# A short clear behind every gather in place of a wait before the third one (preactivation and deformable convolution, 16 images)

## The edit

The wait of the third gather is gone. Behind each gather GpSimd clears a scratch row of 240 f16 elements in all 128 partitions, which nothing reads. There are two sets of four such rows, used in turn by even and odd chunks; before the gathers of a chunk GpSimd waits until the clears up to two chunks back are done (`spaced`).

```diff
@@ -46,6 +46,8 @@
     PER = 4
+    SPACE = 240
+    SPACERS = PER
@@ -81,6 +83,7 @@
+        spacer = sb("spacer", [128, 2 * SPACERS, SPACE], f16)
@@ -135,6 +138,7 @@
+        spaced = sem("spaced")
@@ -356,16 +360,15 @@
                     pool.wait_ge(val_done, count(CHUNKS, t, c - RING + 1))
+                    pool.wait_ge(spaced, count(SPACERS * CHUNKS, t, SPACERS * (c - 1)))
                     pool.sem_inc(pool_passed, 1)
                     for i in range(PER):
-                        if i == 2:
-                            pool.wait_ge(valT_done, count(CHUNKS, t, c - 2))
-                            pool.sem_inc(pool_passed, 1)
                         pool.indirect_dma_start(
                             out=rows[:, (c % RING) * PER + i, :], out_offset=None, in_=tables[u % 2],
                             in_offset=bass.IndirectOffsetOnAxis(
                                 ap=ridx[:, u % 2, half * PER + i, k:k + 1].bitcast(u32), axis=0),
                         ).then_inc(gathered[c % RING][i], 16)
+                        nc.gpsimd.memset(spacer[:, c % 2 * SPACERS + i, :], 0.0).then_inc(spaced, 1)
```

## What the kernel has to compute

```python
    x = x + _L0_conv_ref(_gn(x), L0_conv_W, L0_conv_b)   # grouped 3x3 conv, 8 groups, channels shuffled
    x = x + _L1_conv_ref(_gn(x), ...)

    # in _L1_conv_ref
    out = jax.nn.relu(_bn(_conv1x1(x, conv1_w, conv1_b), ...))       # 512 -> 128 channels
    offset = _conv3x3(out, off_w, off_b)                             # 128 -> 18: (dy, dx) for 9 taps
    out = _deform_conv3x3(out, offset, dconv_w, dconv_b)
    out = _bn(out, ...)
    out = _conv1x1(out, conv2_w, conv2_b)                            # 128 -> 512
    out = jax.nn.relu(_bn(out, ...))

    # in _deform_conv3x3, for each pixel and tap
    val = v00 * wy0 * wx0 + v01 * wy0 * wx1 + v10 * wy1 * wx0 + v11 * wy1 * wx1
    return jnp.einsum('bckhw,ock->bohw', val, w.reshape(Co, C, 9)) + b[None, :, None, None]
```

## Where the time went without the edit

| | |
|---|---|
| time, median of 3 | 2038.15 us (2010.72 to 2044.82) |
| profiled execution: its time, its span | 2036.15 us, 2034.3 us |
| mean granted TensorE clock | 0.914 |
| PE busy | 1661.2 us (82%) |
| DVE busy | 1424.0 us (70%) |
| POOL busy | 1201.7 us (59%) |
| ACT busy | 951.3 us (47%) |
| gathers (queue q0), share of the 16 DMA engines | 51.0% |

### One profiled run, no edit

The page is one execution under the profiler, slowest core; times in us unless marked ns, Lnnn a source line. Parts: engine busy times, 40 slices in busy tenths (PEclk is TensorE's granted clock), DMA queues, the critical chain, the costliest instruction groups (busy, mean ns, idle before and its releaser), DMA issues.

```text
span 2034.3 us, 30610 instructions
## 1 busy us (share of the span) xinstructions
PE 1661.2 (82%) x9504; PEld 792.3 (39%) x9504; DVE 1424.0 (70%) x3577; ACT 951.3 (47%) x1411; POOL 1201.7 (59%) x1160
## 2 busy tenths in 40 slices
PE   4888888888888888799887889888888978877555
PEld 2444434344444434344343444434344434434221
DVE  5447677686877787686877768677776767766553
ACT  6644454454545535454643545455354545423121
POOL 0036666665666666566656566666656656667672
PEclk9988899998999999998988899999989989999675
DMA  7257678687787968688786778878687786767673
GB/s 216 63 176 214 206 203 275 195 270 207 221 272 207 289 193 273 191 238 260 212 265 181 256 217 233 263 204 274 195 256 211 219 262 196 245 194 222 191 218 99
DMA packets 161423, 446.68 MB, mean 220 GB/s; under 512 B 26598, under 2 KB 27238, under 8 KB 161254
## 3 DMA queue, kind: packets, MB, share of 16 engines
q0 software_dynamic: 92160, 302.06, 51.0%
q1 hardware_dynamic: 69094, 142.58, 22.2%
HBM read 373.23 MB, written 71.30 MB: 219 GB/s over the span
## 4 chain that ended last, share of the span: by engine, by line
PE 41%; issue 20%; another core or an unknown queue 11%; ACT 9%; DVE 8%; DMA 5%; POOL 3%; SPq 2%; ACTq 0%; POOLq 0%; DVEq 0%
PE bank L820 15%; PE bank L797 7%; PE bank L788 4%; PE bank L805 4%; POOL sb_rows L364 3%; PE bank L889 3%; PE bank L910 3%; DMA sb_xc<-x 3%; DVE sb_rows L601 3%; PE bank L852 2%; DVE sb_val L609 2%; ACT sb_norm L429 2%; ACT sb_split L442 2%; PE bank L836 2%
## 5 line engine op out<-in xcount | busy, mean ns | idle before, releaser
L364 POOL DMA_INDIRECT sb_rows<-table,sb_ridx x1152 | 1197.5, 1039 | 777.1 <-issue 434.7
L820 PE MATMUL bank<-sb_split,sb_wg 128*64 128x512 f16 x4608 | 613.8, 399 | 85.1 <-issue 71.1
L601 DVE SCALAR_TENSOR_TENSOR sb_rows<-sb_rows,sb_frac 128x256 f32<-128x256 f32 x1152 | 500.3, 480 | 179.1 <-DMA sb_rows<-table,sb_ridx 139.3
L820 PEld LDWEIGHTS bank<-sb_split,sb_wg 128*64 128x64 f16 x4608 | 262.6, 112 | 406.9 <-issue 237.1
L797 PE MATMUL bank<-sb_valT,sb_wd 128*128 128x512 f32 x576 | 347.0, 686 | 12.1 <-issue 9.4
L609 DVE SCALAR_TENSOR_TENSOR sb_val<-sb_rows,sb_frac 128x128 f32<-128x128 f32 x1152 | 328.7, 347 | 28.9 <-PE bank L788 11.5
L788 PE MATMUL bank<-sb_eye_sb,sb_val 128*128 128x128 f32 x1152 | 202.7, 300 | 148.4 <-ACT sb_valT L392 77.6
L392 ACT ACTIVATE sb_valT<-bank 128x512 f32<-128x512 f32 x288 | 173.9, 604 | 227.8 <-remote 126.0
L788 PEld LDWEIGHTS bank<-sb_eye_sb,sb_val 128*128 128x128 f32 x1152 | 132.6, 150 | 311.6 <-issue 242.2
L414 ACT ACTIVATE sb_conv_sb<-bank,sb_bias 128x512 f32<-128x512 f32 x128 | 146.9, 1148 | 222.4 <-remote 133.2
L403 ACT ACTIVATE sb_res<-bank,sb_bn_t,sb_bn_s 128x512 f32<-128x512 f32 x128 | 99.5, 777 | 308.2 <-remote 177.7
(11 more groups left out here) (76 smaller groups left out, 1068.4 us busy)
## 6 DMA issues: line engine op xcount, KB each, us to landing
table<-sb_table_sb SPq DMA_DIRECT2D x144, 256.0 KB
sb_xc<-x SPq DMA_DIRECT2D x64, 512.0 KB
sb_xl<-x SPq DMA_DIRECT2D x128, 256.0 KB
out<-sb_xl SPq DMA_DIRECT2D x128, 256.0 KB
sb_rows<-table,sb_ridx POOLq DMA_INDIRECT x1152
sb_rows<-w_group SPq DMA_DIRECT2D x8, 288.0 KB, 9.3
sb_wd<-w_def SPq DMA_DIRECT2D x1, 576.0 KB
sb_w<-w_in SPq DMA_DIRECT2D x1, 512.0 KB
```

What stands on the lines that cost most here:

```text
L364: pool.indirect_dma_start(out=rows[:, (c % RING) * PER + i, :], out_offset=None, in_=tables[u % 2], in_offset=bass.IndirectOffsetOnAxis(ap ...
L601: op = nc.vector.scalar_tensor_tensor(r[:, 0:2 * CH], r[:, 2 * CH:4 * CH], frac[:, parity, half * PER + i, k, 0:1], r[:, 0:2 * CH], ALU.mu ...
L820: op = nc.tensor.matmul(pair_ps[half][64 * e:64 * e + 64, :], wg[:, 2 * q + e, k, part * GIN:(part + 1) * GIN], plane(split1[:, 2 * q + e, ...
```

## Measured

The edit cost 3.8% of the run time.

The changed kernel took 2102.61 us (median of 10, 2100.87 to 2114.81) against 2045.45 us for the kernel before in the same rounds: 2.8% more by the medians. The ratio on record is 1.0376, 95% interval 1.0315 to 1.0437: it compares means and takes of the ten runs before only the three in the fast state, those within 1.5% of the fastest (2010.72 us). The slowest run before took 2052.55 us and the fastest after 2100.87, so the kernel is slower; by how much, 2.8 or 3.8%, hangs on which runs before are counted. The profiled execution has a span of 2098.2 us at a mean granted clock of 0.895, against 2034.3 us and 0.914.

The account below looks back on a forecast made before the run. TensorE, busy about 100 of 115 us an image, was taken as nearest to a bound, with gathers bounding the light slots. The sum was 2038 - 25 (tie removed) + 32 (clears) = 2045 us, range 1975 to 2130 us.

Parts of the forecast that it names:

- the likeliest case: Whole kernel: no change beyond 2%, at 2045 us; chance 0.49, against 0.20 faster and 0.31 slower.
- a gain of 25 us for the tie's removal: VectorE's waits for gathers: gathers that the ring allows start earlier; 20 to 30 us back, 25 in the sum.
- a cost of 32 us for the clears: Start of each image and light slots: GpSimd catches up more slowly, 2 us an image, some 32 us in 16.
- the worth of the tie: GpSimd's wait before the third gather: mostly slack that the ring's wait takes over; removal gives back 20 to 30 us.
- The pace of the clears: GpSimd's gathers: from 1.25 to likeliest 1.5 us each, 108 us an image of the 115; a clear 0.3 to 0.5 us.
- The prediction's way to slower: GpSimd: no clear hides, pace 1.7 us, 122 us an image sets the period; about 2150 us; slower by over 2% 0.31.

## Review

### Why the prediction was right and wrong

The forecast was 2045 us, no change beyond 2%, with a range of 1975 to 2130; measured were 2102.6 us, 2.8% more by the medians and 3.8% by the ratio. The range held it, the likeliest case did not, and that the range held it was luck: two terms of opposite sign were both wrong. The prediction had a gain of 25 us for the tie's removal and a cost of 32 us for the clears; measured were a cost of 187 us and a gain of about 120.

- **Main cause of the outcome: the tie is gone, not that the clears are there.** With the tie removed and no clears the kernel took 2222.9 us, 9.1% more than before. With the clears and the tie it took 2030.1 us, 0.5% less. The changed kernel, with 2102.6 us, stands between: the loss of the tie, and what the clears give back of it.
- **The step that failed** was the worth of the tie. The prediction took its idle time for slack that the ring's wait takes over (the wait for a free place in the ring of gathered rows), and expected 20 to 30 us of gain from its removal. It named 169.9 us of idle time that end with TensorE's transposes, and 157.4 us with an unknown releaser. By their place before the third gather 156.7 of the 157.4 us are the tie's too, so the tie stopped GpSimd for some 342 us in all. Its removal costs 187 us (2222.9 less 2035.5), though VectorE's wait for gathers falls from 139.3 to 49.0 us. So a wait of an engine that others hardly wait for was doing something for them.
- **The pace of the clears** was forecast at 1.5 us a gather and measured at 1.43; a clear takes 0.31 us, at the low end of the estimate of 0.3 to 0.5. The prediction charged 32 us for it. With the tie in place it costs nothing measurable, and without the tie it gives about 120 us back (2222.9 to 2102.6). Why the slower pace helps an untied GpSimd is not shown. GpSimd at 1.43 us still fits, as forecast: 103 us for the 72 gathers of an image. The prediction's way to slower, GpSimd as the bound, isn't what happened here. It came with clears of 360 elements and a stricter wait for them, at 6.7 us a chunk: 2248.9 us, and VectorE waits 635.2 us for gathers.
- **What the tie does, as far as it was seen.** TensorE has slow stretches: for over 3 us its matmuls come in groups of at most eight, each behind a gap of 0.2 to 1.1 us that no wait explains. In the changed kernel 18 matmuls that take 2.17 us elsewhere take 5.7 in one, with the granted clock at 1.00 for most of it. The tie waits for TensorE's word on its transposes, so it stops GpSimd soon after that word is late. In the kernel before 10 of 13 slow stretches end 1.4 to 3.9 us after GpSimd begins a pause of over 0.6 us, most often at the tie or at the ring. Without tie and clears GpSimd issues on until the ring of 12 gathers is full, and the stretches are 27 with 177 us in place of 13 with 63. In the changed kernel the count is nearly that of before (13 with 81 us), and none of them ends in that time behind such a pause, so a stretch ends without one too. But between chunk 16 of an image and chunk 1 of the next ScalarE and VectorE now stand still for up to 12 us: this part of an image takes 24.4 us against 20.0 with the tie put back, which is the whole difference (123.8 and 119.8 us an image).
- **It isn't the bytes.** With gathers of half the bytes the tie's removal costs as much (2239.9 us against 2030.7).
- **It is not only the number in flight.** With a wait for GpSimd's own landing in the tie's place the kernel took 2130.5 us: half of the loss came back. GpSimd stood before the third gather as long in all as with the tie (345.6 us and 342.3), but in shorter pauses, and it went on through a slow stretch of 11.4 us with pauses of at most 0.82 us.
- **Issuing without a stop is not enough to make slow stretches.** With clears of 360 elements GpSimd issues a gather each 1.53 us and never gets ahead, and no slow stretch was counted. A pause is not enough to end them either: one clear of 960 elements behind each chunk's fourth gather (2101.3 us) leaves 13 of them.
- **Where.** With the clears in, the tie in chunks 0 to 11 alone gives 2047.9 us, in 12 to 17 alone 2095.9 us. My first guess, that it keeps gathers off the stores of the table (chunks 12 to 17), was wrong.
- **What stays open.** That GpSimd's issuing causes TensorE's slow stretches, rather than prolonging what begins for another reason, was not isolated: the order of events in one kernel speaks for it, the stretches that end without a pause in another against. In the kernel with clears of 360 elements TensorE also waits more, so that it has no slow stretch may come from that. What TensorE lacks in them wasn't found. And of the 3 to 4% between the kernel before and the changed one, only the part of the image where it is lost and the tie as the cure are shown.

The clock adds to the loss. In the kernel without tie and clears the windows of 5 us around one stretch read (width, busy us of TensorE, its weight loads, VectorE, ScalarE and GpSimd, then granted clock, DMA share and GB/s):

```profile
1015.00:1020.00 5.00, 3.79 (x21) 1.43 (x18) 2.87 (x9) 0.55 (x2) 3.78 (x5) 1.00 0.92 287
1020.00:1025.00 5.00, 2.77 (x10) 0.57 (x8) 0.73 (x2) 1.25 (x3) 3.91 (x4) 0.62 0.87 256
1025.00:1030.00 5.00, 2.55 (x10) 1.11 (x8) 0.00 (x0) 0.27 (x1) 1.89 (x2) 0.50 0.63 197
1030.00:1035.00 5.00, 5.00 (x18) 3.56 (x18) 3.00 (x11) 2.84 (x5) 0.00 (x0) 0.50 0.29 107
```

TensorE idles in the gaps of the stretch, the granted clock falls from 1.00 to 0.50 (1.2 of 2.4 GHz), and the work behind the stretch begins at half speed: two matmuls of L794 take 2.06 us at 1167.64 in the same kernel, and 1.02 us at full clock at 1173.50. The Trainium skill, "TensorE: Matmul & The Clock Gate", Part 1, says that the array's clock is set by how busy it has been, with 1.2 and 2.4 GHz as its two levels; the trace agrees, with 0.50 and 1.00. Over the run the mean granted clock is 0.878 there, 0.895 in the changed kernel and 0.914 before.

### What to carry to other kernels

A wait that looks like slack may be a throttle: before it is taken away, ask whether the engine that it stops would otherwise run ahead just when another one is behind. If a producer has to be held back, tie it to the progress of the engine that sets the time; fixed work in its place (2102.6 us), or a wait for its own transfers (2130.5 us), gave back only a part of what the tie's removal cost here (2222.9 us, and 2035.5 with the tie). And try one thing at a time: of the two halves of this change one cost 9% by itself and the other nothing, and together they cost 3 to 4%.

### What the runs showed of the hardware

- TensorE's slow stretches don't hang on the gathers' bytes: the "issue" idle time at the convolution's weight loads was 237.1 us before, 417.8 without tie and clears, and 408.9 there with half the bytes. In the changed kernel it was 233.8. The groups of matmuls in a slow stretch begin every 0.7 us or so, or twice that: at 753.24, 754.69 and 756.14 in the changed kernel with GpSimd at 1.43 us, and at 1155.27, 1156.69, 1157.40 and 1158.13 without tie and clears with GpSimd at 1.25. So they don't follow its pace.
- TensorE's word that work is done can come late. Of the 253 updates of the transposes' semaphore that the trace of the kernel before holds, 95 come over 1 us after the end that the profile gives the latest transposes; without tie and clears it is 96 of 245, with clears of 360 elements 1 of 230. The profile models the ends of TensorE's work, and behind a word that comes this late it names no releaser ("remote" in the rows). Why the word is late isn't shown.
- A clear on GpSimd of 240 elements took 0.314 us, one of 360 0.412 and one of 960 0.917: 0.84 ns an element (0.603 us for 720) and about 0.11 us at the start. The Trainium skill, "Trainium Kernel Development and Optimization", NeuronCore Architecture, gives GpSimd 1.2 GHz. A cycle would then be 0.83 ns, and a clear an element a cycle in each partition, which is an estimate from that page; the trace agrees with it, at 0.84 ns. Between two gathers a gap of 0.30 us stands, behind a clear one of 0.17, so a clear of 0.31 us adds only 0.18.
- Single gathers took 5 to 7 us in place of 0.95, six times before (5.2 to 6.6 us) and ten times in the changed kernel, nine of them 6.84 or 6.85 us. What they wait for isn't shown.
